# Rotation stage: column building on GpSimd, spread entries and scaling, and constant matmuls in the other steps

**Profile.** One profiled execution on the slowest core, in us unless ns is written; L12 is line 12 of the kernel. 1 busy time (PEld: TensorE's weight loads), 2 busy tenths in 40 slices (PEclk: granted clock), 3 DMA queues, 4 the chain that ended last, 5 costly groups with the idle time before them and its releaser, 6 DMA issues. The chain is left out here.

```text
span 3023.2 us, 49108 instructions
## 1 busy us (share of the span) xinstructions
PE 2552.2 (84%) x18402; PEld 1683.6 (56%) x18402; DVE 1999.1 (66%) x3862; ACT 1300.8 (43%) x2646; POOL 144.1 (5%) x292
## 2 busy tenths in 40 slices
PE   6477678988995997998899588989895898799788
PEld 3336453345333985335533388989895334533378
DVE  1457658947976645994696665454657895799564
ACT  1000035854883114585488321111114586478521
POOL 0000010000000001001001000000001000100000
PEclk9975577998997998799799799999998799889889
DMA  4200000000001000000000110110000000000100
GB/s 146 49 1 0 0 10 2 17 13 1 9 17 43 1 17 10 5 14 12 1 13 18 40 40 8 32 40 0 1 0 26 1 17 13 1 6 17 48 1 32
DMA packets 46218, 54.32 MB, mean 18 GB/s; under 512 B 21769, under 2 KB 36315, under 8 KB 45744
## 3 DMA queue, kind: packets, MB, share of 16 engines
q1 hardware_dynamic: 46034, 51.83, 6.0%
HBM read 47.93 MB, written 2.70 MB: 17 GB/s over the span
## 5 line engine op out<-in xcount | busy, mean ns | idle before, releaser
L1301 DVE TENSOR_REDUCE mx<-row_ps 128x2 f32<-128x1024 f32 x768 | 918.6, 1220 | 84.6 <-PE row_ps L1204 80.2
L1282 ACT ACTIVATE pr<-cps 128x512 f32<-128x512 f32 x1536 | 825.2, 600 | 167.3 <-PE cps L1223 145.2
L1204 PE MATMUL row_ps<-ks,qs 54*128 54x512 f32 x1536 | 473.4, 499 | 50.9 <-DVE mx L1301 45.3
L1223 PE MATMUL cps<-qs,ks 56*128 56x512 f32 x1536 | 507.9, 491 | 6.5 <-ACT pr L1282 2.9
L1237 PE MATMUL o_ps<-pr,val 128*32 128x256 f32 (+1 forms) x5760 | 485.0, 412 | 0.0
L1223 PEld LDWEIGHTS cps<-qs,ks 56*128 56x128 f32 x1536 | 212.2, 191 | 340.4 <-ACT pr L1282 273.0
L1508 ACT ACTIVATE oT<-up 128x512 f32<-128x512 f32 (+1 forms) x240 | 133.3, 555 | 555.8 <-PE up L799 543.3
L797 PE MATMUL up<-hh,w1h 128*128 (+1 forms) x864 | 249.9, 289 | 66.4 <-DVE w L723 66.4
L1204 PEld LDWEIGHTS row_ps<-ks,qs 54*128 54x128 f32 x1536 | 194.2, 208 | 126.7 <-DVE mx L1301 118.3
L1531 PE MATMUL dn<-w2h,gh 128*128 128x288 f32 x864 | 255.4, 296 | 0.0
L1532 PE MATMUL dn<-w2l,gh 128*128 128x288 f32 x864 | 255.0, 295 | 0.0
(11 more groups left out here) (265 smaller groups left out, 3314.1 us busy)
## 6 DMA issues: line engine op xcount, KB each, us to landing
inv_b<-inv_d SPq DMA_DIRECT2D x168, 64.0 KB, 2.0
w2r<-in_fc_w SPq DMA_DIRECT2D x6, 1296.0 KB
w1r<-in_fc_w SPq DMA_DIRECT2D x12, 576.0 KB
wa<-in_ada_w SPq DMA_DIRECT2D x6, 864.0 KB
wv<-in_rot_W SPq DMA_DIRECT2D x3, 1536.0 KB
sums<-o_sb SPq DMA_DIRECT2D x168, 2.0 KB, 1.8
wqr<-in_qkv_w SPq DMA_DIRECT2D x6, 432.0 KB
w1r<-in_fc_w SPq DMA_DIRECT2D x18, 144.0 KB
```

The source lines that it names most:

```text
L1204: mm = pe.matmul(row_ps[half][:, h, :], qs[r:r + KD, p, t * P:t * P + P], ks[r:r + KD, p, half * 512:half * 512 + 512], start=True, stop=True)
L1223: pe.matmul(col_ps[n % 3][:, :], ks[r:r + KA, p, kt * P:kt * P + P], qs[r:r + KA, p, qh * 512:qh * 512 + 512], start=True, stop=True).then ...
L1282: act.activation(pr[:, c % 3, e, :], col_ps[n % 3][:, :], ACT.Exp).then_inc(col_free.sem, 1)
L1301: dve.tensor_reduce(mx[:, p % 2, :, t, half], row_ps[half][:, :, :], AX_X, ALU.max).then_inc(rowmax.sem, 1)
```

**Old kernel.**

| what | value |
|---|---|
| median of 3 runs | 2997.3 us (2995.75 to 3005.31) |
| profiled execution, its own time / its span | 3024.96 / 3023.2 us |
| TensorE, VectorE, ScalarE, GpSimd busy, share of the span | 84%, 66%, 43%, 5% |
| rotation stage: first step's product, last square root, next stage's first instruction | 70.5, 366.0, 393.6 us |
| granted TensorE clock, 70 to 140, 208 to 396, 396 to 471 us | 1.00, 0.50, 0.82 |
| start of the same small VectorE operation (v) in three plain steps before the scaling, code unrolled | 196.72, 200.57, 204.43 us |
| the same in loops | 75.25, 79.52 us |
| last bytes of the stage's loads, from the DMA share (0.31 in 90 to 95 us, 0.00 after) | before 95 us |
| the four products of a Taylor or squaring step on TensorE (0.69 and 0.90 us, one after the other) | 1.6 us |
| VectorE tensor_scalar 128x256, while GpSimd clears memory / soon after it | 2.70 / 0.40 us |

**Reference program.**

```python
def _rotation(cond, W, b):
    v = silu(cond) @ W.T + b                      # D*(D-1)/2 entries, D = 64
    A = zeros((B, D, D)); A[:, iu, ju] = v; A[:, ju, iu] = -v
    return expm(A)

U, _ = qr(P)                                      # P: 288 x 64
R = _rotation(cond, W, b)
z = einsum('btn,nd->btd', x, U)
z_rot = einsum('btd,bde->bte', z, R)
x = x + einsum('btd,nd->btn', z_rot - z, U)
```

**Modification.** The triangular inverse is taken out. GpSimd makes the 64 columns of U one by one beside the steps, on a second copy of P (zu), from each step's factors; ScalarE waits for GpSimd to have read a step's row before it overwrites it. The entries are spread over twelve steps, with two of the 24 matmuls in each, and begin seven steps earlier. The scaling, which stood between two steps, is cut into six pieces, each beside a step. In the 52 steps without entries, TensorE multiplies the identity by itself six times (128x128, into a spare PSUM bank that nothing reads) behind the step's products. At the end, the last products use four PSUM banks in place of two.

```diff
+    spare = [bank(f"spare{k}", ctx) for k in range(2)]
     KROWS = (P, P, R)
     tri = sb("tri", [RK, 2, RK], ctx=ctx)
-    pT = sb("pT", [RK, C], ctx=ctx)
     uT = sb("uT", [RK, C], ctx=ctx)
-    power = sb("power", [RK, 2, RK], ctx=ctx)
-    prod = sb("prod", [RK, RK], ctx=ctx)
-    tmp = sb("tmp", [RK, RK], ctx=ctx)
-    s1 = sb("s1", [RK, 8], ctx=ctx)
+    zu = sb("zu", [QR_P, QR_T, RK], ctx=ctx)
+    u = sb("u", [QR_P, QR_T, RK], ctx=ctx)
+    ucol = sb("ucol", [QR_P, QR_T, RK], ctx=ctx)
+    nvq = sb("nvq", [QR_P, 2], ctx=ctx)
+    nrow = sb("nrow", [QR_P, RK], ctx=ctx)
...
-    NL = 3 + 3 + B
-
-
-    AT_ENTRIES, AT_NORM, AT_TERMS, AT_SQUARES = 16, 28, 28, 40
+    NL = 2 + 3 + B
+
+
+
+    AT_ENTRIES, AT_NORM, AT_TERMS, AT_SQUARES = 9, 23, 30, 42
+    CHUNKS = 8
+    FILLERS = 6
...
-            dve.wait_ge(loaded.sem, loaded.at(32))
+            dve.wait_ge(loaded.sem, loaded.at(48))
             dve.tensor_copy(e[:, :], ident[0:QR_P, 0:1]).then_inc(qr_row.sem, 1)
-            repeat(dve, 0, AT_ENTRIES + 1, lambda j, n, u: reflect(j))
+            repeat(dve, 0, AT_ENTRIES + 2, lambda j, n, u: reflect(j))
             dve.wait_ge(w2_loaded.sem, w2_loaded.at(16 * NL))
-            repeat(dve, AT_ENTRIES + 1, 8, lambda j, n, u: reflect(j, lambda: entries(n, u)))
+            with dve.Fori(0, CHUNKS // 2) as i:
+                reflect(3 * i + (AT_ENTRIES + 2), lambda: entries(2 * i, 0))
+                reflect(3 * i + (AT_ENTRIES + 3), lambda: entries(2 * i + 1, 1))
+                reflect(3 * i + (AT_ENTRIES + 4))
             step.n = products = 8
...
+            AFTER = AT_ENTRIES + 2 + 3 * (CHUNKS // 2)
+            for j in range(AFTER, AT_NORM + 1):
+                reflect(j)
+
+            def skewed():
+                dve.wait_ge(grid_in.sem, grid_in.at(16 * B))
+                product()
+                tr = two[0:RK, 0:B * RK].rearrange("p (b c) -> p b c", b=B)
+                step(dve.tensor_tensor(skew[:, :, 0, :], up[:, :, :], tr, ALU.subtract))
+                step(dve.tensor_scalar(skew[:, :, 1, :], skew[:, :, 0, :], -1.0, None, ALU.mult))
+                step(dve.tensor_tensor(absA[:, :, :], skew[:, :, 0, :], skew[:, :, 1, :], ALU.max))
+
+            def row_sums():
+                mark["ones"] = step(dve.memset(onesr[:, :], 1.0))
+                mark["sums"] = step(dve.tensor_reduce(rs[:, :], absA[:, :, :], AX_X, ALU.add))
+
...
+            for n, beside in enumerate((skewed, row_sums, largest, compared, chosen, first_term)):
+                reflect(AT_NORM + 1 + n, beside)
+            for j in range(AT_NORM + 7, AT_TERMS + 1):
+                reflect(j)
...
             product()
...
+            mark["uT"] = step(dve.tensor_copy(uT[:, :], wide[0:RK, 0:C]))
             product()
             for b in range(B):
-                mark["g", b] = step(dve.tensor_copy(g_u[:, b, :], (wide if b == 0 else wide2)[0:RK, 0:C]))
+                mark["g", b] = step(dve.tensor_copy(g_u[:, b, :], spare[b][0:RK, 0:C]))
             for i in range(3 * B):
                 K = KROWS[i % 3]
                 product()
                 mark["m", i] = step(dve.tensor_copy(m_rot[0:K, i // 3, i % 3, :],
-                                                    (wide if i % 2 == 0 else wide2)[0:K, 0:C]))
+                                                    (wide, wide2, dots, two)[i % 4][0:K, 0:C]))
...
+                act.wait_ge(row_taken.sem, row_taken.at(j))
...
-            def products(j):
+            def products(j, filled=True):
...
+                if filled:
+                    for _ in range(FILLERS):
+                        pe.matmul(spare[1][:, 0:P], ident[:, :], ident[:, :], start=True, stop=True)
...
+            def entry(c, t, into):
+                if t == 0:
+                    pe.wait_ge(dve_done.sem, dve_done.at(c - 1))
+                mm = pe.matmul(into[0:B, :], s_thirds[:, t, :],
+                               wv[:, t, bass.ds(c, 1), :].rearrange("p o c -> p (o c)"),
+                               start=t == 0, stop=t == QR_T - 1)
+                if t == QR_T - 1:
+                    done(mm)
...
             def with_term(j, i):
                 products(j)
+                after("first")
                 pe.wait_ge(g_split.sem, g_split.at(i))
                 four(skew).then_inc(up_ready.sem, 1)
...
-            def with_entries(j, c, u):
-                products(j)
-                entries(c, u)
-
             repeat(pe, 0, AT_ENTRIES, lambda j, n, u: products(j))
             pe.wait_ge(w2_loaded.sem, w2_loaded.at(16 * NL))
-            repeat(pe, AT_ENTRIES, 8, with_entries)
-            repeat(pe, AT_ENTRIES + 8, AT_NORM - AT_ENTRIES - 8, lambda j, n, u: products(j))
+            with pe.Fori(0, CHUNKS // 2) as i:
+                products(3 * i + AT_ENTRIES, False)
+                entry(2 * i, 0, wide)
+                entry(2 * i, 1, wide)
+                products(3 * i + (AT_ENTRIES + 1), False)
+                entry(2 * i, 2, wide)
+                entry(2 * i + 1, 0, wide2)
+                products(3 * i + (AT_ENTRIES + 2), False)
+                entry(2 * i + 1, 1, wide2)
+                entry(2 * i + 1, 2, wide2)
+            for j in range(AT_ENTRIES + 3 * (CHUNKS // 2), AT_NORM + 1):
+                products(j)
             pe.wait_ge(grid_in.sem, grid_in.at(16 * B))
             for b in range(B):
                 mm = pe.transpose(two[0:RK, b * RK:(b + 1) * RK], up[:, b, :], ident[0:RK, 0:RK])
             done(mm)
+            products(AT_NORM + 1)
+            products(AT_NORM + 2)
             after("sums")
             done(pe.transpose(wide[0:B, 0:RK], rs[:, :], ident[0:RK, 0:RK]))
+            products(AT_NORM + 3)
             after("norm")
             done(pe.matmul(wide2[0:RK, 0:B], onesr[:, :], bigd[:, :], start=True, stop=True))
-            after("first")
-
-            repeat(pe, AT_NORM, AT_TERMS - AT_NORM, lambda j, n, u: products(j))
+            for j in range(AT_NORM + 4, AT_TERMS):
+                products(j)
...
+            pe.wait_ge(u_step.sem, u_step.at(6 * RK))
+            for t in range(QR_T):
+                mm = pe.transpose(wide[0:RK, t * QR_P:(t + 1) * QR_P], u[:, t, :], ident[0:QR_P, 0:QR_P])
+            done(mm)
             after("uT")
             for b in range(B):
-                mm = pe.matmul((wide if b == 0 else wide2)[0:RK, 0:C], term[:, b, 1, :], uT[:, :],
-                               start=True, stop=True)
+                mm = pe.matmul(spare[b][0:RK, 0:C], term[:, b, 1, :], uT[:, :], start=True, stop=True)
             done(mm)
-            after(("g", 1))
             for i in range(3 * B):
-                if i > 1:
-                    after(("m", i - 2))
+                if i % 3 == 0:
+                    after(("g", i // 3))
+                if i > 3:
+                    after(("m", i - 4))
                 K, s = KROWS[i % 3], i % 3
-                done(pe.matmul((wide if i % 2 == 0 else wide2)[0:K, 0:C], uT[:, s * P:s * P + K],
+                done(pe.matmul((wide, wide2, dots, two)[i % 4][0:K, 0:C], uT[:, s * P:s * P + K],
                                g_u[:, i // 3, :], start=True, stop=True))
-    loaded.passed(32)
+
+        @block.gpsimd
+        def _(pool):
+            def column(j):
+
+                def after(n):
+                    pool.wait_ge(u_step.sem, u_step.at(6 * j + n))
+
+                pool.wait_ge(qr_step.sem, qr_step.at(9 * j + 8))
+                pool.tensor_tensor(nvq[:, 0:1], ya[:, 1, j:j + 1], small[:, 2:3], ALU.add).then_inc(u_step.sem, 1)
+                after(1)
+                pool.tensor_tensor(nvq[:, 1:2], nvq[:, 0:1], small[:, 5:6], ALU.mult).then_inc(u_step.sem, 1)
+                pool.tensor_scalar(nrow[:, :], wr[:, 1, :], nvq[:, 0:1], None, ALU.mult).then_inc(u_step.sem, 1)
+                after(3)
+                pool.tensor_tensor(nrow[:, :], nrow[:, :], ya[:, 1, :], ALU.add).then_inc(row_taken.sem, 1)
+                pool.tensor_scalar(u[:, :, j:j + 1], zu[:, :, j:j + 1], nvq[:, 1:2], -1.0,
+                                   ALU.mult, ALU.mult).then_inc(u_step.sem, 1)
+                after(4)
+                pool.wait_ge(row_taken.sem, row_taken.at(j + 1))
+                pool.tensor_tensor(ucol[:, :, :], nrow[:, :].unsqueeze(1).broadcast_to([QR_P, QR_T, RK]),
+                                   u[:, :, j:j + 1].broadcast_to([QR_P, QR_T, RK]), ALU.mult
+                                   ).then_inc(u_step.sem, 1)
+                after(5)
+                pool.tensor_tensor(zu[:, :, :], zu[:, :, :], ucol[:, :, :], ALU.subtract).then_inc(u_step.sem, 1)
+                after(6)
+
+            pool.wait_ge(loaded.sem, loaded.at(48))
+            for j in range(RK):
+                column(j)
```

More of the change, by code:

```diff
@@ L162, in build @@
         qr_step = signal("qr_step")
+        row_taken = signal("row_taken")
+        u_step = signal("u_step")
         x = sb("x", [P, NT, C])
@@ L337, in rotation @@
                 wide2 = bank("wide2", ctx)
```

(76 more changed lines are left out.)

**After the run.** New time over old: 0.9953, so close to no change.

The changed kernel takes 2987.85 us (median of 20 executions, 2983.76 to 2995.95), the kernel before 2997.22 us (20 executions); 9.4 us less by the medians. By the means of the 20 times it is 15.4 us, since the long executions of the kernel before count there; the recorded ratio, 0.9953 with a 95% interval of 0.9937 to 0.9969, lies between the two.

A forecast was written before the change was run, and what follows sets the result against it. The rotation stage, one chain of 64 steps with nothing beside it, was taken to pass every gain or loss to the kernel. Savings of 54 us, less 16 us for GpSimd, gave 2958 us, range 2932 to 3008.

The forecast's parts named there:

- the entries: Rotation's entry steps: six instructions take 5.28 us where 2.43 are free; four in each of twelve steps save about 10 us.
- the clock: Rotation's products: if constant matmuls raise TensorE's clock, 1.22 us shrink to about 0.7 in 52 steps, 26 us saved.
- The inverse and the banks: End of the rotation stage: removing the inverse saves 11 us, four PSUM banks some 2 more.
- The scaling: Rotation step with the scaling: ScalarE waited about 5.5 us more than in others, nearly all of which can hide.
- The rival named in the prediction: Taylor and squaring steps: at 1.2 GHz, fillers push 1.6 us of products into the chain; near 3030 us; slower: 0.19.
- GpSimd: Rotation steps: VectorE held beside GpSimd's columns costs 0.25 us a step, 16 us added.

**Why the prediction was right in direction and four times too large.**

The forecast was 39 us less (2958 us); 9.4 us were measured by the medians. The direction was right, and 2987.85 us lies in the range given, but the sum was wrong in two of its terms: the entries and the clock.

**The main cause: the median execution of the kernel before already ran its entries at the higher clock, and the change lost that clock there.** The step of the prediction that failed is "six instructions take 5.28 us where 2.43 are free", from which it booked 10 us of gain for spreading the entries over twelve steps. That was read from a 3025 us execution. In one of 2996.8 us, as most are, a profile of the unchanged kernel has the same six in 2.74 us and the eight entry steps in 32.8 us in place of 52.0. These 19.2 us are nearly all of the 19.4 by which the stage is shorter there, and most of the 21.5 between the means of the two groups of times. The change puts four instructions into each of twelve steps without constant matmuls; its clock fell to 0.50 there, four took 3.58 us, and the steps 4.92 us each (59.0 in all).

The mean of all other steps, without the one that held the scaling, is 4.29 us before and 4.22 after. Eight such steps would be 34.3 us, so the entries were 1.6 below them before; twelve would be 50.7, so they were 8.3 above them after. That is 9.9 us lost where 10 were booked as gained, 20 of the 30 us that are missing. In the long execution the entries were 17.7 us above, so against that one the change gained 9.3: the term was right for the profile that it was read from, and the forecast took it off the median of other executions. With constant matmuls put into the twelve entry steps as well, these took 4.09 us and the kernel 2981.0 us, so the clock is what was lost there. Why four instructions a step did not hold it stays open.

So the 63 intervals between the steps sum to 274.5 us in the short execution of before and 274.4 after. The entries' 9.9 us use up the 5.7 of the scaling and the 4.3 that the other steps gained (0.07 us over 63 intervals), where the clock less GpSimd's cost had been booked with 26 - 16 = 10. What the kernel gained is the end of the stage: ScalarE's wait there fell from 27.48 to 15.56 us, 11.9 us less. With 0.7 us later at the first step and 3.0 us more behind the stage in this pair of traces, that is 8.3; 9.4 was measured.

**The inverse and the banks: right.** 13 us were expected, 11.9 came.

**The scaling: right.** 5.5 us were expected. The step with the scaling took 10.0 us against a mean of 4.29, 5.7 too many; the six steps with its pieces take 3.86 us each.

**The clock: right in kind, mis-sized.** The second step that failed is "the 1.22 us shrink to about 0.7 in 52 steps: 26 us". The products do shrink, to 0.72 us, where the clock is up. But without the constant matmuls the change takes 2994.61 us, so they are worth 6.8 us in it; on the kernel before, alone, 12.5 us. Two things ate the rest. One is GpSimd, told below. The other is that the clock does not stay up: it was 0.83 and 0.82 on average in the Taylor terms and squarings. The rival named in the prediction, that constant matmuls at 1.2 GHz push the four products of such a step into the chain, happens there in single steps. A squaring step of the changed kernel at the lower clock, and one at the higher:

```profile
293.05 2.87 PE L614 MATMUL spare<-ident 128*128 128x128 f32 x12
...
295.86 0.69 PE L637 MATMUL two<-term 64*128 64x64 f32 x2
...
303.19 1.56 PE L614 MATMUL spare<-ident 128*128 128x128 f32 x12
...
304.68 0.43 PE L637 MATMUL two<-term 64*128 64x64 f32 x2
```

The same twelve instructions take 2.87 us or 1.56; the squaring's products start 2.8 us behind the first of them or 1.5, and the step at the lower clock took 5.65 us. So the twenty squarings gained nothing: 4.43 us each, 4.40 without constant matmuls, 4.36 before. The Trainium skill ("TensorE: Matmul & The Clock Gate", section "What's actually happening") says that the lower clock is the default and that activity releases it. The traces agree where the constant matmuls stand: 1.22 us without them, 0.72 behind them. They do not agree in the entries, where TensorE was busy for 58.97 of 59 us and its clock stayed at 0.50; there the measurement decides.

**GpSimd: right in kind, and the size partly by luck.** 16 us were set aside for VectorE being held 0.25 us a step; with GpSimd's part left out, and U with it, the kernel took 2972.09 us, 15.8 less. Not all of that is a hold-up. In the profiles 2.0 us are the last wait, and 5.6 lie in the entry steps, five of which kept the raised clock without the columns. What the traces show as held is less: VectorE's second small operation took 0.2 us or more in 18 of 63 steps, 4.6 us over its sum in the trace without GpSimd, and the one behind it was longer in 8 steps, 2.7 us. Without the constant matmuls the two are 1.0 us over it together, so the cost comes with the raised clock. With the products half a microsecond shorter, the second operation falls on GpSimd's update of zu (its second copy of P): it starts at 85.73 us beside an update that runs from 85.58 to 86.17, takes 0.45 us in place of 0.16, and ends at 86.18. The Trainium skill ("SBUF — State Buffer", section "SBUF: two separate sides") tells of a port pair that VectorE and GpSimd lock in turn: an operation of VectorE with two inputs in SBUF waits for the whole of a GpSimd operation that reads SBUF and started first. The held operation has two such inputs and ends with the update, so the trace agrees.

**What to carry to other kernels.**

Before a profile is taken as the kernel's usual execution, its own time belongs beside the spread of the timed ones: 3025 against a median of 2997 us told that some stage was 20 us or more longer in it, and this was the very stage being changed. Work moved for another reason can also change TensorE's clock: the two profiles with a raised clock ahead of four entry instructions a step lost it among them, while six a step held it in one profile and lost it in another. So whoever raises the clock with constant matmuls should look at the clock of every stretch, those without them above all. And a chain that is sped up on one engine meets the next engine's operations at new moments: beside GpSimd's columns two small operations of VectorE were held 1.0 us in all at the lower clock, and 7.3 us with the constant matmuls.

**What was not expected of the hardware.**

In the rotation before, 70 to 140 us, the granted clock is shown as 1.00 while the products took 1.22 us, as they do at 0.50. In the change without constant matmuls it is shown as 1.00 from 70 to 350 us, with all products at 1.17 to 1.23. So the mean clock of an execution does not tell the two kinds apart by its size: long ones of before show 0.921 (3017.61 us) or 0.882 (3026.01 us), short ones 0.885 (2996.80 us). That nothing had been recorded up to there, and 1.00 stands for that, would explain it, but is not shown. The duration of one matmul of known shape is the safer reading. The Trainium skill ("TensorE: Matmul & The Clock Gate", section "Seeing it yourself") warns that these records can't be fully trusted; this trace agrees.

The eight entry steps of one unchanged kernel ran at either clock from execution to execution, 19 us apart in total, and four filled steps ahead of them did not settle it: two of ten executions still took 3017.93 and 3019.32 us.
